# Second layer of a two-layer metaformer block: three scans a step become two, and GpSimd adds the carried states to the drive

## The chip, the cores and the metric

The kernel runs on one core of one Trainium2 chip. The metric is device time in microseconds: 1571.74 us is the median of three timed runs, which lie between 1571.59 and 1573.79 us. The profile below comes from one more execution of the same program.

## The reference, cut to what matters

The program has two layers, each a convolution with a state-space scan and then a quantised feed-forward block. The change touches only the state-space part (Mamba) of the second layer. For each of 4 batches there are 4096 positions, 96 channels and 16 states per channel:

```
A  = -exp(A_log)
dt = softplus(dt_r @ dt_w + dt_b)
def step(h, inp):                       # over the 4096 positions
    da = exp(dt_t[..., None] * A)
    h  = da * h + (dt_t * x_t)[..., None] * B_t[:, None, :]
    y  = einsum('bdn,bn->bd', h, C_t)
    return (h, y)
```

`da` is called the decay here, and the product `dt_t * x_t * B_t` the drive.

## The kernel before, in words

The whole program is written engine by engine: each engine has its own instruction list in a fixed order, and semaphores tie the lists together. There is no scheduler. The phases follow one another; the change lies in `mid1_phase`, which takes 690 of the 1573 us.

**Tiling.** A unit is 512 positions of one batch. There are 8 stretches of 512 positions times 4 batches, so 32 units (`UNITS`). Unit u + 4 continues unit u: it is the same batch, one stretch later. A unit has four steps; step k = 4u + n takes states 4n to 4n + 3 (for `state` the index is k modulo 16). One step works on [128, 3, 512] tiles: a partition holds one of 4 states and one of 32 channels, and the 3 rows (`J`) are the three groups of 32 channels.

**A step.** GpSimd multiplies the drive (`drive(k)`, tile `m_ub`, three buffers). ScalarE computes the decay row by row (`decay(k)`, three `Exp` activations into `m_qa`, which lies in PSUM and has a single buffer). VectorE scans row by row (`scans(k)`, three instructions, tile `m_h`, three buffers), each with its carried state `state[:, k % 16, j]` as initial value. ScalarE copies the three last columns of `m_h` into `state` (`keep(k)`). VectorE multiplies `m_h` by the C rows that TensorE has spread over the partitions (`times_c`, tile `m_g`), and TensorE sums over the states into `m_qy`.

Since `m_qa` has one buffer, `decay(k + 1)` writes row j only after the scan of row j of step k has read it: the semaphore `scanned` counts the scans.

**Order.** Each engine runs `turns(step)`: for t from -5 to 32 and s from 0 to 3 it calls its own `step(t, s, 4t + s)`. So the position in the list says what comes before what on an engine. ScalarE does `decay(k + 1)` and `keep(k)` in each turn, and behind them:

- s = 1: `y_evict(t - 1)` and `window(t + 4, t + 3)`: a table load, four Silu activations (`m_xa`, `m_gt`, `m_sz`, `m_xm`), a table load
- s = 2: `tail_of`, `u_of(t + 4)` (copies `m_qm` to `m_acc`), `middle(t + 2)`
- s = 3: `softplus(t + 3)` between two table loads
- s = 0: `rows_out(t + 2)` (copies `m_bcr` and `m_cp` out of PSUM)

GpSimd does `drive(k + 2)` in each turn; at s = 2 it puts `du_of(t + 2)` (tile `m_dldu`) ahead of it and `outputs(t - 1)` (tile `m_yo`) behind it; at s = 0 `rest_of(t + 2)` comes behind it (tile `m_rest`, which waits for ScalarE's `rows_out`), at s = 3 `least_of(t + 2)` (tile `m_cp`). Both of these are preceded by `alone(...)`, which waits until all earlier work of GpSimd is complete. VectorE does `scans(k)` and then `times_c(k - 1)`. SyncE issues all loads and stores of the phase.

Below, k = 4t + 1, 4t + 2, ... name the steps by the turn in which VectorE scans them. The start of a step is the start of its first scan.

Of the kernel before, what the change touches and what calls it, by code (L numbers as in the profile page):

```python
# [1288 lines left out]
def mid1_phase(nc, D, G, sems, past):  # L1289

    with ExitStack() as scope:
# [339 lines left out]
        def _(act):  # L1631

            def window(a, b):
# [105 lines left out]
            def keep(k):  # L1739
                if not steps(k):  # L1740
                    return
                act.wait_ge(scanned, 3 * k + 3)
                nc.scalar.activation(state[:, k % NS, :], h[k % 3][:, :, CH - 1], ACT.Identity).then_inc(kept, 1)

            def step(t, s, k):
                decay(k + 1)
# [406 lines left out]
```

## Time and profile before

| | us |
|---|---|
| median of three runs | 1571.74 |
| profiled execution, its own time | 1574.98 |
| span of that execution | 1573.1 |
| first scan of the phase to its last product by C | 731.69 to 1420.1 |
| VectorE busy in the whole span | 1204.5 (77%) |
| ScalarE busy | 1105.6 (70%) |
| GpSimd busy | 942.6 (60%) |
| TensorE busy, matrix multiplications | 1182.8 (75%) |
| mean granted clock of TensorE, share of full | 0.786 |

The span is what the hardware profiler recorded; the execution's own time is 1.9 us more. Busy shares are over the whole program, of which the phase at stake is less than half. A duration in a row is the length of one instruction's record. Two instructions of one engine that follow each other without a wait overlap a little in the records, so the distance from start to start is what an instruction takes of its engine. In a timeline, the brackets tell how long the engine was idle before a row and which instruction released it.

### The profile page before, as it was taken

How to read it: one execution, taken by the hardware profiler on the slowest of the kernel's cores; microseconds unless marked ns; L12 is line 12 of the kernel's file. 1: busy time of each engine (PE TensorE's matmuls, PEld its weight loads, DVE VectorE, ACT ScalarE, POOL GpSimd, SP SyncE). 2: the span in 40 equal slices, each digit the busy share in tenths (PEclk: the TensorE clock that was granted, in tenths of full speed). 3: DMA queues.
4: the chain of work that ended last, by engine and by line, in shares of the span. 5: the costliest groups of instructions: out<-in, count | busy, mean ns of one | idle time of the engine just before them, and what ended most of it. 6: DMA issues, size and time to landing. Idle time of an engine off the chain costs nothing. (4 is left out here: it accounts for less than half of the span.)

```text
span 1573.1 us, 14685 instructions
## 1 busy us (share of the span) xinstructions
PE 1182.8 (75%) x3828; PEld 434.9 (28%) x3828; DVE 1204.5 (77%) x1195; ACT 1105.6 (70%) x1643; POOL 942.6 (60%) x493
## 2 busy tenths in 40 slices
PE   3999926656553777777888888888888888555995
PEld 2344301111111555522222222222222222002563
DVE  1555738989892767603999999999999999992775
ACT  2577356767651777648888888888889898741664
POOL 2500039999994333216888888889888888950000
PEclk8999955555555999978888888888888888555997
DMA  5444381200002233218888777787777886726572
GB/s 148 114 144 120 92 179 42 103 4 38 17 25 89 76 101 96 78 47 203 188 187 185 179 171 180 180 188 179 172 175 181 183 189 152 161 46 130 125 177 56
DMA packets 136431, 200.56 MB, mean 127 GB/s; under 512 B 26739, under 2 KB 68770, under 8 KB 135564
## 3 DMA queue, kind: packets, MB, share of 16 engines
q1 hardware_dynamic: 133740, 196.15, 51.1%
q10 hardware_dynamic: 2160, 2.61, 0.7%
q0 software_dynamic: 448, 0.85, 0.2%
q8 instruction: 32, 0.52, 0.1%
q14 instruction: 51, 0.42, 0.1%
HBM read 145.93 MB, written 53.63 MB: 127 GB/s over the span
## 5 line engine op out<-in xcount | busy, mean ns | idle before, releaser
L1776 DVE TENSOR_TENSOR_SCAN m_h<-m_qa,m_state,m_ub 128x512 f32<-128x512 f32 x384 | 464.3, 1265 | 63.3 <-POOL m_ub L1363 56.6
L1363 POOL TENSOR_TENSOR m_ub<-m_dlb,m_bt 128x1536 f32<-128x1536 f32 x128 | 440.5, 3442 | 16.8 <-DMA m_dlb<-scratch_dldu 6.5
L1727 ACT ACTIVATE m_qa<-m_dlb,k_a 128x512 f32<-128x512 f32 x384 | 250.8, 681 | 54.6 <-DVE m_h L1776 50.7
L1787 DVE TENSOR_TENSOR m_g<-m_h,m_qc 128x1536 f32<-128x1536 f32 x128 | 221.8, 1733 | 10.1 <-DVE m_h L1776 8.6
L1084 POOL TENSOR_TENSOR b_u<-b_dl,b_z 128x1024 f32<-128x1024 f32 x48 | 124.6, 2596 | 154.8 <-DMA b_z<-scratch_z 150.4
L1570 PE MATMUL m_qm<-m_xa,k_u_taps 96*96 96x512 f32 x192 | 156.2, 981 | 30.3 <-ACT m_sz L1655 29.6
L1609 PE MATMUL m_qy<-m_g,k_seld 128*32 128x512 f32 x768 | 162.8, 716 | 0.0
L949 PE MATMUL b_qb<-b_bc,k_pack_sel 96*128 96x512 bf16 x96 | 58.9, 614 | 101.1 <-DVE b_u L1031 92.7
L1095 POOL TENSOR_TENSOR b_y<-b_y,b_g 128x1024 f32<-128x1024 f32 x48 | 130.1, 2710 | 4.0 <-DVE b_g L1053 4.0
L1592 PE MATMUL m_qc<-m_cp,k_selc 112*128 112x512 bf16 x128 | 53.6, 419 | 98.8 <-DVE m_g L1787 98.8
L1385 POOL TENSOR_TENSOR m_rest<-m_bcr,m_cp 16x512 f32<-16x512 f32 x32 | 36.9, 1152 | 105.8 <-ACT m_cp L1696 76.0
L1031 DVE TENSOR_TENSOR b_u<-b_u,b_qb 128x512 f32<-128x512 f32 x96 | 65.4, 682 | 40.3 <-PE b_qb L949 27.3
L1524 PE MATMUL m_qf<-m_cva,k_conv 113*96 113x504 f32 (+1 forms) x192 | 91.2, 612 | 5.0 <-PEq L1115 5.0
L991 ACT ACTIVATE b_qa<-b_dl,b_a 128x1024 f32<-128x1024 f32 x48 | 53.6, 1118 | 57.8 <-DVE b_h L1042 57.6
L530 PE MATMUL n_q<-a_cv,k_conv 113*96 113x504 f32 (+1 forms) x192 | 91.4, 613 | 1.8 <-DVE a_acc L549 1.8
L1570 PEld LDWEIGHTS m_qm<-m_xa,k_u_taps 96*96 96x96 f32 x192 | 47.0, 264 | 140.7 <-issue 139.2
L1042 DVE TENSOR_TENSOR_SCAN b_h<-b_qa,b_h,b_u 128x1024 f32<-128x1024 f32 x36 | 84.4, 2344 | 0.0
L549 DVE SCALAR_TENSOR_TENSOR a_acc<-a_low,k_pack_d,n_q 96x512 f32<-96x512 f32 x32 | 23.8, 743 | 57.8 <-PE n_q L530 33.2
L940 PE MATMUL b_qdt<-b_dt,b_wdt 75*128 75x512 bf16 x96 | 51.4, 625 | 21.0 <-DMA b_dt<-in_ones 14.9
L984 ACT ACTIVATE b_dl<-b_qdt 128x512 f32<-128x512 f32 x96 | 52.1, 595 | 20.7 <-PE b_qdt L940 19.0
L1053 DVE TENSOR_TENSOR b_g<-b_h,b_qc 128x512 f32<-128x512 f32 x96 | 65.3, 681 | 0.8 <-PE b_qc L949 0.8
L1592 PEld LDWEIGHTS m_qc<-m_cp,k_selc 112*128 112x128 bf16 x128 | 13.0, 102 | 187.8 <-issue 187.8
(186 smaller groups left out, 2356.3 us busy)
## 6 DMA issues: line engine op xcount, KB each, us to landing
m_dlb<-scratch_dldu SPq DMA_DIRECT2D x128, 384.0 KB, 10.0
m_bt<-scratch_brow SPq DMA_DIRECT2D x128, 256.0 KB, 5.9
scratch_dldu<-m_dldu SPq DMA_DIRECT2D x32, 384.0 KB, 3.1
scratch_z<-a_z SPq DMA_DIRECT2D x24, 256.0 KB, 6.3
b_z<-scratch_z SPq DMA_DIRECT2D x3, 2048.0 KB, 11.7
scratch_y<-b_y SPq DMA_DIRECT2D x12, 512.0 KB, 2.6
c_y<-scratch_y SPq DMA_DIRECT2D x16, 384.0 KB, 3.4
scratch_gate<-m_gt SPq DMA_DIRECT2D x32, 192.0 KB, 3.6
```

Of the source, the lines that this page charges most:

```text
L530: last = self.nc.tensor.matmul(out[:, :, o], self.pairs[:, tap, :], src[:, :, i], start=(tap == 1), stop=(tap == 2))
L1042: nc.vector.tensor_tensor_scan(h[s][:, way], q_a[s][:, way], u[s][:, way], carried, ALU.mult, ALU.add).then_inc(scanned, 1)
L1084: nc.gpsimd.tensor_tensor(by_column(u[s][:], col), by_column(dl[i % DL][:], col), seen(z[j % 2][:], col, piece), ALU.mult).then_inc(u_read ...
L1095: nc.gpsimd.tensor_tensor(part, part, by_column(g[i % 2][:], col), ALU.add).then_inc(added, 1)
L1363: nc.gpsimd.tensor_tensor(ub[k % 3][:], dlb[u % 2][:, J:2 * J, :], bcast(bt[u % 2][:, n, :], J), ALU.mult).then_inc(ub_ready, 1)
L1524: nc.tensor.matmul(out[:, :, o], G["conv1"][:, tap, :], src[:, :, i], start=(tap == 1), stop=False)
L1570: last = nc.tensor.matmul(q_m[:], G["u_taps"][:, k, :], xa[v % HIST][:, k:k + CH], start=(k == 0), stop=(k == 2))
L1592: nc.tensor.matmul(q_c[:], G["selc"][:, 4 * n:4 * n + 4, :], cp[u % 4][:], start=True, stop=True).then_inc(c_mm, 1)
L1609: last = nc.tensor.matmul(q_y[32 * j:32 * j + 32, :], G["seld"][:], g[k % 2][:, j, :], start=(n == 0), stop=(n == 3))
L1727: nc.scalar.activation(q_a[:, j, :], dlb[u % 2][:, j, :], ACT.Exp, scale=G["a1"][:, j, n:n + 1]).then_inc(da, 1)
L1776: nc.vector.tensor_tensor_scan(h[k % 3][:, j, :], q_a[:, j, :], ub[k % 3][:, j, :], state[:, k % NS, j:j + 1], ALU.mult, ALU.add).then_inc ...
L1787: nc.vector.tensor_tensor(g[k % 2][:], h[k % 3][:], bcast(q_c[:], J), ALU.mult).then_inc(read, 1)
```

## The change

Three things change in `mid1_phase`.

1. The second and third scan of a step become one over 1024 columns, rows 1 and 2 end to end, with the constant 0.0 as initial value. For the recurrence to start afresh in each row, column 0 of the decay rows 1 and 2 is held at zero (cleared once, and the `Exp` of these rows now writes columns 1 to 511), and the carried state enters as an addition to column 0 of the drive: decay at column 0 times the carried state.
2. That addition is prepared and made by GpSimd with help of ScalarE: `edges(u)` multiplies dt at column 0 by A for all four steps of a unit (128x8), ScalarE's `edge_decay(u)` takes `Exp` of it, `carry_of(u)` multiplies by the states (128x8), and `join(k)` adds two columns to the drive of step k (128x2, in place). `join(k + 1)` stands behind `drive(k + 2)` in the turn. VectorE's scans now wait for the join (`ub_ready`), no longer for the drive alone (`ub_made`). The last loads that wait for `ub_ready` (`load_rows`) wait for the join too.
3. ScalarE's `u_of(t + 4)` moves from s = 2 to s = 3, ahead of `softplus`. The table loads back to the log/exp table are left out in turns with t below -1.

```
             def drive(k):
...
                 if k >= 3:
-                    pool.wait_ge(scanned, 3 * (k - 3) + 3)
+                    pool.wait_ge(scanned, 2 * (k - 3) + 2)
                 nc.gpsimd.tensor_tensor(ub[k % 3][:], dlb[u % 2][:, J:2 * J, :], bcast(bt[u % 2][:, n, :], J),
-                                        ALU.mult).then_inc(ub_ready, 1)
+                                        ALU.mult).then_inc(ub_made, 1)
+
+            def edges(u):
...
+                pool.wait_ge(dlb_loaded[u % 2], 64 * (u // 2 + 1))
+                if u >= 1:
+                    pool.wait_ge(carried, u)
+                nc.gpsimd.tensor_tensor(edge[:], bcast(dlb[u % 2][:, 1:J, 0], 4),
+                                        G["a1"][:, 1:J, :].rearrange("p j n -> p n j"), ALU.mult).then_inc(edged, 1)
+
+            def carry_of(u):
...
+                pool.wait_ge(edge_da, u + 1)
+                if u >= 4:
+                    pool.wait_ge(kept, 4 * (u - 4) + 4)
+                at = 4 * (u % B)
+                nc.gpsimd.tensor_tensor(carry[u % 2][:], edge[:], state[:, at:at + 4, 1:J], ALU.mult).then_inc(carried, 1)
+
+            def join(k):
...
+                u, n = divmod(k, 4)
+                pool.wait_ge(ub_made, k + 1)
+                pool.wait_ge(carried, u + 1)
+                first = ub[k % 3][:, 1:J, 0]
+                nc.gpsimd.tensor_tensor(first, first, carry[u % 2][:, n, :], ALU.add).then_inc(ub_ready, 1)
...
             def step(t, s, k):                      # GpSimd
                 if s == 2:
                     du_of(t + 2)
+                if s == 2:
+                    edges(t + 1)
                 drive(k + 2)
+                if s == 3:
+                    carry_of(t + 1)
+                join(k + 1)
                 if s == 2:
                     outputs(t - 1)
                 if s == 0:
                     alone(k + 3, t + 2, t - 1)
                     rest_of(t + 2)
...
                 for j in range(J):                  # ScalarE, decay
 
                     if k >= 1:
-                        act.wait_ge(scanned, 3 * (k - 1) + j + 1)
-                    nc.scalar.activation(q_a[:, j, :], dlb[u % 2][:, j, :], ACT.Exp,
+                        act.wait_ge(scanned, 2 * (k - 1) + (1 if j == 0 else 2))
+                    elif j == 1:
+                        act.wait_ge(cleared, 1)
+                    at = 0 if j == 0 else 1
+                    nc.scalar.activation(q_a[:, j, at:CH], dlb[u % 2][:, j, at:CH], ACT.Exp,
                                          scale=G["a1"][:, j, n:n + 1]).then_inc(da, 1)
+
+            def edge_decay(u):
...
+                act.wait_ge(edged, u + 1)
+                nc.scalar.activation(edge[:], edge[:], ACT.Exp).then_inc(edge_da, 1)
...
             def step(t, s, k):                      # ScalarE
                 decay(k + 1)
                 keep(k)
+                if s == 2:
+                    edge_decay(t + 1)
                 if s == 1:
                     y_evict(t - 1)
-                    window(t + 4, t + 3)
+                    window(t + 4, t + 3, t)
                 if s == 2:
                     tail_of(t + 5)
-                    u_of(t + 4)
                     middle(t + 2)
                 if s == 3:
-                    softplus(t + 3)
+                    u_of(t + 4)
+                    softplus(t + 3, t)
...
-                for j in range(J):                  # VectorE, scans
-                    dve.wait_ge(da, 3 * k + j + 1)
-                    nc.vector.tensor_tensor_scan(h[k % 3][:, j, :], q_a[:, j, :], ub[k % 3][:, j, :],
-                                                 state[:, k % NS, j:j + 1], ALU.mult, ALU.add).then_inc(scanned, 1)
+                dve.wait_ge(da, 3 * k + 1)
+                nc.vector.tensor_tensor_scan(h[k % 3][:, 0, :], q_a[:, 0, :], ub[k % 3][:, 0, :],
+                                             state[:, k % NS, 0:1], ALU.mult, ALU.add).then_inc(scanned, 1)
+
+                dve.wait_ge(da, 3 * k + 3)
...
+                rows = (x[:, 1:J, :].rearrange("p j t -> p (j t)") for x in (h[k % 3], q_a, ub[k % 3]))
+                nc.vector.tensor_tensor_scan(*rows, 0.0, ALU.mult, ALU.add).then_inc(scanned, 1)
```

GpSimd's list before the change, from a `least_of` (`m_cp2`) over the drive of step 4t + 2 (the one that `m_parted` precedes), `rest_of` and the drive of step 4t + 3 to the turn s = 3; the buffer of `m_ub` is the step modulo 3:

```order
351 L1395 TENSOR_TENSOR m_cp2<-m_rest,m_cp2 16x512 [waits m_middle_out,m_du_ready,m_c_mm,m_ub_ready,m_y_ready]
352 L1363 TENSOR_TENSOR m_ub0<-m_dlb1,m_bt1 128x1536 [waits m_scanned,m_parted]
353 L1385 TENSOR_TENSOR m_rest<-m_bcr3,m_cp3 16x512 [waits m_top_out,m_parted,m_du_ready,m_middle_out,m_ub_ready,m_y_ready]
354 L1363 TENSOR_TENSOR m_ub1<-m_dlb1,m_bt1 128x1536 [waits m_scanned,m_rest_out]
355 L1412 TENSOR_TENSOR m_dldu1<-m_dldu1,m_xm3 96x512 [waits m_delta]
356 L1363 TENSOR_TENSOR m_ub2<-m_dlb0,m_bt0 128x1536 [waits m_scanned,m_dlb_loaded0,m_bt_loaded0]
357 L1406 TENSOR_TENSOR m_yo0<-m_yq,m_sz2 96x512 [waits m_y_stored0,m_sz_ready,m_y_out]
```

The same place in GpSimd's list after the change (in a unit whose buffers carry other numbers; line 1394 is `join`, 1375 `edges`):

```order
418 L1427 TENSOR_TENSOR m_cp1<-m_rest,m_cp1 16x512 [waits m_du_ready,m_middle_out,m_ub_ready,m_c_mm,m_ub_made,m_y_ready]
419 L1365 TENSOR_TENSOR m_ub2<-m_dlb0,m_bt0 128x1536 [waits m_scanned,m_parted]
420 L1394 TENSOR_TENSOR m_ub1<-m_ub1,m_carry0 128x2 [waits m_carried,m_ub_made]
421 L1417 TENSOR_TENSOR m_rest<-m_bcr2,m_cp2 16x512 [waits m_top_out,m_du_ready,m_parted,m_ub_ready,m_middle_out,m_ub_made,m_y_ready]
422 L1365 TENSOR_TENSOR m_ub0<-m_dlb0,m_bt0 128x1536 [waits m_scanned,m_rest_out]
423 L1394 TENSOR_TENSOR m_ub2<-m_ub2,m_carry0 128x2 [waits m_carried,m_ub_made]
424 L1444 TENSOR_TENSOR m_dldu0<-m_dldu0,m_xm2 96x512 [waits m_delta]
425 L1375 TENSOR_TENSOR m_edge<-m_dlb1,k_a1 128x8 [waits m_carried,n_squared]
426 L1365 TENSOR_TENSOR m_ub1<-m_dlb1,m_bt1 128x1536 [waits m_scanned,n_squared,n_log]
427 L1394 TENSOR_TENSOR m_ub0<-m_ub0,m_carry0 128x2 [waits m_carried,m_ub_made]
428 L1438 TENSOR_TENSOR m_yo1<-m_yq,m_sz1 96x512 [waits a_zeroed,m_sz_ready,m_y_out]
```

The drive of a step (419, `m_ub2`) is finished by its join only at 423, behind `rest_of` (421) and the next drive (422); the join of 422's buffer is 427, behind `du_of`, `edges` and a further drive.

ScalarE's list before the change, from the end of the window (s = 1) over s = 2 and s = 3 to `rows_out` (s = 0):

```order
914 L1662 ACT_TABLE_LOAD
915 L1727 ACTIVATE m_qa<-m_dlb0,k_a1 128x512 [waits m_scanned] x3
916 L1743 ACTIVATE m_state<-m_h2 128x3 [waits m_scanned]
917 L1673 ACTIVATE m_xa2<-m_xa3 96x2 [waits m_u_mm,m_xa_ready]
918 L1682 ACTIVATE m_acc<-m_qm 96x512 [waits m_xm_ready,m_u_mm]
919 L1704 ACTIVATE m_cp2<-m_rest 16x512 [waits m_c_mm,m_rest_out]
920 L1727 ACTIVATE m_qa<-m_dlb1,k_a1 128x512 [waits m_scanned,m_dlb_loaded1]
921 L1727 ACTIVATE m_qa<-m_dlb1,k_a1 128x512 [waits m_scanned] x2
922 L1743 ACTIVATE m_state<-m_h0 128x3 [waits m_scanned]
923 L1710 ACT_TABLE_LOAD
```

And the same stretch after the change:

```order
961 L1700 ACT_TABLE_LOAD
962 L1769 ACTIVATE m_qa<-m_dlb0,k_a1 128x512 [waits m_scanned]
963 L1769 ACTIVATE m_qa<-m_dlb0,k_a1 128x511 [waits m_scanned] x2
964 L1793 ACTIVATE m_state<-m_h2 128x3 [waits m_carried,m_scanned]
965 L1776 ACTIVATE m_edge<-m_edge 128x8 [waits m_edged]
966 L1711 ACTIVATE m_xa2<-m_xa3 96x2 [waits m_u_mm,m_xa_ready]
967 L1742 ACTIVATE m_cp2<-m_rest 16x512 [waits m_c_mm,m_rest_out]
968 L1769 ACTIVATE m_qa<-m_dlb1,k_a1 128x512 [waits m_scanned,n_squared]
969 L1769 ACTIVATE m_qa<-m_dlb1,k_a1 128x511 [waits m_scanned] x2
970 L1793 ACTIVATE m_state<-m_h0 128x3 [waits m_carried,m_scanned]
971 L1720 ACTIVATE m_acc<-m_qm 96x512 [waits m_xm_ready,m_u_mm]
972 L1748 ACT_TABLE_LOAD
```

The copy to `m_acc` has moved behind the next three decay rows and their state copy, and the small `Exp` of `m_edge` is new.

## Rows read from the trace of the kernel before

**Rows 1.** The page: the engines' busy time, and the group of the scans.
```profile
PE 1182.8 (75%) x3828; PEld 434.9 (28%) x3828; DVE 1204.5 (77%) x1195; ACT 1105.6 (70%) x1643; POOL 942.6 (60%) x493
...
L1776 DVE TENSOR_TENSOR_SCAN m_h<-m_qa,m_state,m_ub 128x512 f32<-128x512 f32 x384 | 464.3, 1265 | 63.3 <-POOL m_ub L1363 56.6
```

**Rows 2.** Phase's window: length; PE, PEld, DVE, ACT, POOL busy; clock; DMA share; GB/s.
```profile
727.00:1428.00 701.00, 568.76 (x1581) 148.37 (x1579) 668.80 (x512) 591.09 (x954) 584.33 (x252) 0.80 0.73 169
```

**Rows 3.** Timeline of VectorE (start, length, instruction, count, idle before), five steps.
```profile
1015.38 3.63 DVE L1776 TENSOR_TENSOR_SCAN m_h<-m_qa,m_state,m_ub 128x512 f32<-128x512 f32 x3
1018.92 1.73 DVE L1787 TENSOR_TENSOR m_g<-m_h,m_qc 128x1536 f32<-128x1536 f32 x1
1020.57 3.63 DVE L1776 TENSOR_TENSOR_SCAN m_h<-m_qa,m_state,m_ub 128x512 f32<-128x512 f32 x3
...
1026.19 3.63 DVE L1776 TENSOR_TENSOR_SCAN m_h<-m_qa,m_state,m_ub 128x512 f32<-128x512 f32 x3 [0.35 <-ACT m_qa L1727]
1030.79 1.75 DVE L1787 TENSOR_TENSOR m_g<-m_h,m_qc 128x1536 f32<-128x1536 f32 x1 [0.96 <-DVE m_h L1776]
1032.46 3.63 DVE L1776 TENSOR_TENSOR_SCAN m_h<-m_qa,m_state,m_ub 128x512 f32<-128x512 f32 x3
```

**Rows 4.** Timeline of ScalarE in the same stretch.
```profile
1019.04 0.69 ACT L1727 ACTIVATE m_qa<-m_dlb,k_a 128x512 f32<-128x512 f32 x1 [0.48 <-DVE m_h L1776]
...
1025.37 1.91 ACT L1727 ACTIVATE m_qa<-m_dlb,k_a 128x512 f32<-128x512 f32 x3
...
1029.05 0.59 ACT L1682 ACTIVATE m_acc<-m_qm 96x512 f32<-96x512 f32 x1 [1.53 <-PE m_qm L1570]
...
1032.25 0.21 ACT L1743 ACTIVATE m_state<-m_h 128x3 f32<-128x3 f32 x1
...
1035.67 1.91 ACT L1727 ACTIVATE m_qa<-m_dlb,k_a 128x512 f32<-128x512 f32 x3
1037.74 0.59 ACT L1692 ACTIVATE m_bcr<-m_qg 32x512 f32<-32x512 f32 x1
1038.24 0.57 ACT L1696 ACTIVATE m_cp<-m_qg 16x512 bf16<-16x512 f32 x1
```

**Rows 5.** Timeline of GpSimd in the same stretch, from `rest_of` on.
```profile
1039.13 1.15 POOL L1385 TENSOR_TENSOR m_rest<-m_bcr,m_cp 16x512 f32<-16x512 f32 x1 [3.22 <-DVE m_h L1776]
1040.36 3.44 POOL L1363 TENSOR_TENSOR m_ub<-m_dlb,m_bt 128x1536 f32<-128x1536 f32 x1
1043.76 1.26 POOL L1412 TENSOR_TENSOR m_dldu<-m_dldu,m_xm 96x512 f32<-96x512 f32 x1
1044.98 3.44 POOL L1363 TENSOR_TENSOR m_ub<-m_dlb,m_bt 128x1536 f32<-128x1536 f32 x1
```

**Rows 6.** The first layer's scans, by line (ns min/median/max, first and last start).
```profile
L1042 DVE TENSOR_TENSOR_SCAN b_h<-b_qa,b_h,b_u x36: 2343/2344/2347, 231.5 to 471.7; 128x1024 f32<-128x1024 f32 x36
L1042 DVE TENSOR_TENSOR_SCAN b_h<-b_qa,b_u x12: 2282/2283/2291, 226.6 to 457.1; 128x1024 f32<-128x1024 f32 x12
```

**Rows 7.** GpSimd's groups by shape (busy us, mean ns): its shortest with elementwise work.
```profile
L1143 POOL TENSOR_TENSOR c_ys<-c_ysq 128x256 f32<-128x256 f32 x16 | 11.6, 724 | 83.1 <-ACT c_ysq L1238 83.1
...
L231 POOL COPY k_wdt<-raw 32x16 f32<-32x16 f32 x6 | 1.0, 188 | 0.1
...
L1342 POOL MEMSET m_xa<- 96x2 f32 x5 | 0.2, 96 | 28.5 <-POOLq L1115 28.5
```

**Rows 8.** Timeline of TensorE: the C rows that the late product of rows 3 reads.
```profile
1030.32 0.38 PE L1592 MATMUL m_qc<-m_cp,k_selc 112*128 112x512 bf16 x1
```

**Rows 9.** Timeline of GpSimd at the head of the phase: the first two drives.
```profile
728.17 6.82 POOL L1363 TENSOR_TENSOR m_ub<-m_dlb,m_bt 128x1536 f32<-128x1536 f32 x2 [6.48 <-DMA m_dlb<-scratch_dldu]
```

**Rows 10.** Timeline of the queue of SyncE: the first unit's store of the drive.
```profile
710.28 0.40 SPq L1456 DMA_DIRECT2D scratch_dldu<-m_dldu  x1
```

**Rows 11.** Timeline of VectorE: scans of steps 3 and 119.
```profile
745.60 3.62 DVE L1776 TENSOR_TENSOR_SCAN m_h<-m_qa,m_state,m_ub 128x512 f32<-128x512 f32 x3
...
1370.78 3.63 DVE L1776 TENSOR_TENSOR_SCAN m_h<-m_qa,m_state,m_ub 128x512 f32<-128x512 f32 x3
```

More of the change, by code:

```diff
@@ L1308, in mid1_phase @@
         state = m.sb("m_state", [P, NS, J])
+        edge = m.sb("m_edge", [P, 4, J - 1])
+        carry = [m.sb(f"m_carry{r}", [P, 4, J - 1]) for r in range(2)]
         q_a = m.ps("m_qa", [P, J, CH])
@@ L1314, in mid1_phase @@
          xa_ready, gt_ready, sz_ready, xm_ready, tail, u_out, bc_out, top_out, rest_out, middle_out, parted, da, kept,
-         du_ready, ub_ready, delta, scanned, read, y_out, y_ready) = (
+         du_ready, ub_ready, delta, scanned, read, y_out, y_ready, ub_made, edged, edge_da, carried, cleared) = (
             m.sem(f"m_{n}") for n in (
@@ L1318, in mid1_phase @@
                 "xa_ready", "gt_ready", "sz_ready", "xm_ready", "tail", "u_out", "bc_out", "top_out", "rest_out", "middle_out", "parted", "da", "kept",
-                "du_ready", "ub_ready", "delta", "scanned", "read", "y_out", "y_ready"))
+                "du_ready", "ub_ready", "delta", "scanned", "read", "y_out", "y_ready", "ub_made", "edged", "edge_da", "carried", "cleared"))
         cv_loaded, gt_stored, dldu_stored, dlb_loaded, bt_loaded, y_stored = (
@@ L1361, in drive @@
                 if k >= 3:
-                    pool.wait_ge(scanned, 3 * (k - 3) + 3)
+                    pool.wait_ge(scanned, 2 * (k - 3) + 2)
                 nc.gpsimd.tensor_tensor(ub[k % 3][:], dlb[u % 2][:, J:2 * J, :], bcast(bt[u % 2][:, n, :], J),
-                                        ALU.mult).then_inc(ub_ready, 1)
+                                        ALU.mult).then_inc(ub_made, 1)
+            def edges(u):
+                if not exists(u):
+                    return
+                pool.wait_ge(dlb_loaded[u % 2], 64 * (u // 2 + 1))
[4 more added lines that the diff above has]
+            def carry_of(u):
+                if not exists(u):
+                    return
+                pool.wait_ge(edge_da, u + 1)
[4 more added lines that the diff above has]
+            def join(k):
+                if not steps(k):
+                    return
+                u, n = divmod(k, 4)
[3 more added lines that the diff above has]
+                nc.gpsimd.tensor_tensor(first, first, carry[u % 2][:, n, :], ALU.add).then_inc(ub_ready, 1)
             lo, mid, top = (slice(at, at + NS) for at in C_PARTS)
@@ L1373, in alone @@
                 if drives > 0:
-                    pool.wait_ge(ub_ready, min(drives, 4 * UNITS))
+                    pool.wait_ge(ub_made, min(drives, 4 * UNITS))
+                if drives > 1:
+                    pool.wait_ge(ub_ready, min(drives - 1, 4 * UNITS))
                 pool.wait_ge(du_ready, products)
@@ L1631, in _, with window @@
         def _(act):
-            def window(a, b):
+            def window(a, b, t):
                 if not (exists(a) or exists(b)):
@@ L1704, in middle, with softplus @@
                 nc.scalar.activation(cp[v % 4][64:64 + NS, :], rest[64:64 + NS, :], ACT.Identity).then_inc(middle_out, 1)
-            def softplus(v):
+            def softplus(v, t):
                 if not exists(v):
@@ L1741, in keep @@
                     return
[L1742 removed]
+                act.wait_ge(scanned, 2 * k + 2)
+                if k >= NS:
+                    act.wait_ge(carried, (k - NS) // 4 + 5)
                 nc.scalar.activation(state[:, k % NS, :], h[k % 3][:, :, CH - 1], ACT.Identity).then_inc(kept, 1)
@@ L1763, in _ @@
         def _(dve):
+            nc.vector.memset(q_a[:, 1:J, 0], 0.0).then_inc(cleared, 1)
             dve.wait_ge(zeroed, NZ)
```

12 lines of the change are left out of this document (9 added, 3 removed).

## The prediction

> **What bounds the kernel now.** I read the page first, then the busy time of the phase's window, then the timelines of VectorE, ScalarE and GpSimd over one unit, and last the order of GpSimd's list before and after. On the page VectorE has the most work and the scans are its largest group [rows 1]. In the window of the phase it is busy for 668.8 of 701 us, ScalarE for 591, GpSimd for 584 [rows 2]. The reader is to see two things in this: VectorE sets the floor, and the two others have only some 15% of slack, so that an order in their lists can bind although their sum doesn't.
>
> The timeline shows it. From one set of scans to its product is 3.54 us (1.18 us a scan), from the product to the next scans 1.65: a step takes VectorE 5.19 us, a unit of four 20.76 [rows 3]. Yet from step 3 to step 119, 29 units, the mean is (1370.78 - 745.60) / 29 = 21.56 us [rows 11]. The missing 0.8 us is in two places. First, the scans of step 4t + 3 start at 1026.19, 10.81 after those of 4t + 1, where two steps take 10.38. They start 0.82 behind the start of the first decay row at 1025.37, with which ScalarE's window ends [rows 3, 4]. So the window decides: last scan of 4t + 1, third decay row (3.66 behind the start of that step), state copy, window, decay of 4t + 3. Second, one product comes 1.05 late (4.60 behind its scans where 3.54 is usual): its C rows left TensorE at 1030.32 + 0.38 [rows 3, 8].
>
> **The change on VectorE alone.** A scan of 1024 columns takes 2.344 us with an initial value from memory and 2.283 with a constant [rows 6]. A record is about 0.08 longer than the distance to the next start (1.26 to 1.18, 1.73 to 1.65), so the long scan costs 2.20. A step: 1.18 + 2.20 + 1.65 = 5.03, 0.16 less, 20.12 a unit. Over 128 steps that would be 20 us. It holds only if nothing else is late.
>
> **What it does to the order of the others.** I count from the start of the scans of step 4t + 3 (0), in a unit in which nothing comes from before.
>
> ScalarE: the decay rows 1 and 2 of the next step both need the end of the long scan. They start at 1.18 + 2.28 + 0.05 = 3.51, where 0.05 is a little over what passes between the end of the scans (1015.38 + 3.63) and the decay row at 1019.04 [rows 3, 4]. The second follows 0.62 later (three take 1.91, one 0.67), the state copy 0.65 behind it: 4.78. Behind that stands `u_of`, new here, 0.61 with its gap (0.59 in its row). Before, it waited 1.53 at s = 2, until 1029.05, that is 2.86 behind the scans of 4t + 3; it now stands at 4.99, so that wait goes. From the state copy at 1032.25 to the decay rows at 1035.67 are 3.42 (two table loads, softplus), to the copy of `m_cp` at 1038.24 another 2.57, to `m_rest` on GpSimd another 0.89 [rows 4, 5]. So `rest_of` starts at 4.78 + 0.61 + 3.42 + 2.57 + 0.89 = 12.27. It stood at 12.94 before (1039.13 - 1026.19): moving `u_of` gains here. The small `Exp` of the edges costs about one state copy, 0.2, at s = 2, and is off this path.
>
> GpSimd: `rest_of` 1.23 (1039.13 to 1040.36), then `drive(4t + 7)` 3.40 (to 1043.76) [rows 5]. Only behind it does `join(4t + 6)` come: 12.27 + 1.23 + 3.40 = 16.90. VectorE wants step 4t + 6 at three steps, 15.09. Before, that drive was complete a whole drive earlier and needed nothing behind `rest_of`. Here is the new wait: the drive is ready, but its two added columns are queued behind work that waits for ScalarE.
>
> The trace has no join. The nearest rows of GpSimd: a memset of two columns 0.10, a copy of 16 columns 0.19, an elementwise operation with two inputs over 256 columns 0.72 [rows 7]; the 512 columns of `m_dldu` take 1.26 [rows 5], so that from 256 to 512 a straight line meets zero columns at 0.19. I take 0.19, and keep 0.10 and 0.72 as ends. The row shows 0.19 for a tiny copy. [...] No run here shows a two-input operation that small.
>
> So scans of 4t + 6 start at 16.90 + 0.19 + 0.05 = 17.14, 2.05 late. Scans of 4t + 7: VectorE itself allows 17.14 + 5.03 = 22.17. GpSimd: join 0.19, `du_of` 1.22, edges 0.19, drive 3.40, join 0.19, 0.05 from 16.90 on: 22.14. ScalarE's window: step 4t + 5 starts at 10.06; its third decay row now at 4.13 instead of 3.66, so the window allows 10.06 + 10.81 + 0.47 = 21.34. The largest counts: a unit takes 22.17. TensorE's late C rows are covered: they came 1030.79 - 1026.19 = 4.60 behind a scan that the window had released, and that scan is now 0.8 later than the window allows.
>
> The other small operations (`carry_of`, the joins at s = 0 and s = 3) have room: behind 22.17 come `outputs` 1.2, drive 3.4, carry and join 0.5, done at 27.3 for step 4t + 8, due at 27.2; the next join at 32.1, due at 32.2. These are just in time. Loads: they are issued about 1 to 2 us later, since they wait for the join; the units are longer too, so I cost them at nothing. If that cover went, GpSimd would wait at `edges` for `m_dlb`.
>
> **Sum.** 29 units at 22.17 instead of 21.56: +17.7; the last of them lacks `u_of`: -0.6. Tail: the last 8 steps have no work of later units on ScalarE and run at 5.03: -1.3. Head: the table loads left out (1.28 each) shorten ScalarE's fill, but the first store of the drive is issued at 710.28 with no wait for GpSimd before it [rows 10], and the first `m_dlb` lands at 728.1 as before: nothing. Then the first scan needs edges, two drives instead of one, carry and join: 728.17 + 0.19 + 6.80 + 0.27 + 0.24 = 735.67 [rows 9]. Step 1: `least_of` 1.23, drive 3.40, join: 740.6. Step 2 waits for `rest_of`, which ScalarE releases at 735.67 + 3.51 + 0.62 + 0.65 + 0.21 + 0.50 + 0.89 = 742.0; 1.23 + 3.40 + 0.24 later 746.9. Step 3: 751.9, where it was 745.60 [rows 11]: +6.3. Together +22.1. The profiled execution took 1574.98 us itself (span 1573.1), so 1597.1 for such an execution; it lay 3.2 above the median of the runs, and against the median the sum gives 1571.74 + 22.1 = **1594 us**.
>
> With 0.10 for the small operations, a unit is 22.08, the sum +19, time 1591. With 0.72, the path through `du_of` and edges decides: 16.90 + 3 x 0.72 + 1.22 + 3.40 + 0.05 = 23.73, that is +62 for the 29 units and some +9 in the head: 1641.
>
> **Rivals.**
> - *VectorE's floor decides* (faster). For it: VectorE is the busiest engine and is bound in 95% of the phase. Against it: ScalarE's window already delays one step per unit, and GpSimd's order adds 2 us. Time: 29 x (20.12 - 21.56) = -41.8, tail -1.3, head +5.2 (three steps of 5.03 behind 735.67): 1534.
> - *The joins slip in without binding, and the window decides* (no change to slightly slower). It would need `rest_of` to run 2 us earlier than its rows. A unit takes 21.34, and up to 0.35 more where TensorE's lateness comes in every third: 29 x (-0.22 to +0.13), head +5.2, tail -1.3: 1569 to 1579.
> - *Small operations on GpSimd are dear*: the same queue, with 0.45 us or more each. From about 0.2 the path over `du_of` decides, and each further 0.1 costs 29 x 0.3 = 9 us: over 1617 from 0.45 on, 1641 at 0.72.
> - *The long scan is no cheaper than two* (the change doesn't do what it says): a step takes 5.19, the unit 22.33, time 1600. The rows of the first layer, with a decay in PSUM as well, speak against it. It is inside the range.
>
> **Chances.** Forecast (GpSimd's join behind `rest_of` binds, small operations below 0.45): 0.78, of which the last rival takes 0.05. Dear small operations: 0.10. Window decides: 0.06. VectorE's floor: 0.06. About 0.2% (3 us) is what a measurement of this kernel can tell from no change. Slower: 0.78 + 0.10 + half of 0.06 = 0.91, less 0.02 for chains that I have not seen: 0.89. Same 0.04, faster 0.07. Range 1583 to 1618: below, the bound 1591 less a quarter of a microsecond per unit for my readings of gaps; above, small operations of 0.45.
>
> **What would show it.** In the profile after: the long scan at 2.28; the scans of steps 4t + 2 start some 7.1 us behind those of 4t + 1, released by GpSimd's join, and the join sits behind a drive behind `m_rest`; the next step 5.0 behind; units of 22.2; the first scan some 4 us later; the idle time before the scans, released by GpSimd, about 2 us x 30. ScalarE waits for VectorE at rows 1 and 2 of most steps. Wrong would be the forecast if the scans of 4t + 2 start 5.03 behind those of 4t + 1, if units take under 21.6, or if the joins' records are longer than 0.3.

## The result, and the profile after

The changed kernel takes 1592.61 us (median of four runs, 1591.91 to 1594.18), the kernel before 1572.76 in the same comparison: ratio 1.0122, 95% interval 1.0095 to 1.0149. It is slower by 20 us. The profiled execution has a span of 1590.3 us.

The page of the changed kernel, its busy line and the groups of the phase (columns as in [rows 1]):

```profile
PE 1187.9 (75%) x3828; PEld 436.1 (27%) x3828; DVE 1185.0 (75%) x1068; ACT 1099.8 (69%) x1670; POOL 973.2 (61%) x685
...
L1769 ACT ACTIVATE m_qa<-m_dlb,k_a 128x511 f32<-128x511 f32 (+1 forms) x384 | 250.3, 681 | 107.8 <-DVE m_h L1835 88.7
L1835 DVE TENSOR_TENSOR_SCAN m_h<-m_qa,m_ub 128x1024 f32<-128x1024 f32 x128 | 289.6, 2263 | 0.0
L1828 DVE TENSOR_TENSOR_SCAN m_h<-m_qa,m_state,m_ub 128x512 f32<-128x512 f32 x128 | 163.6, 1278 | 100.4 <-POOL m_ub L1394 100.4
```

VectorE has less to do (1185.0 us instead of 1204.5) and the long scan is as cheap as forecast. But in front of the first scan of a step there are 100.4 us of idle time, all released by the join (line 1394); 55.0 of them are the fill of the phase, so 45 us fall on the other 31 waits. Before, these waits were 63.3 us with 53.7 in the fill [rows 1]. ScalarE's decay rows now wait for the long scan for 88.7 us.

The timeline of VectorE over one unit, steps 4t + 3 to 4t + 7 (answers to [rows 3]):

```profile
1016.69 1.27 DVE L1828 TENSOR_TENSOR_SCAN m_h<-m_qa,m_state,m_ub 128x512 f32<-128x512 f32 x1
1017.88 2.26 DVE L1835 TENSOR_TENSOR_SCAN m_h<-m_qa,m_ub 128x1024 f32<-128x1024 f32 x1
1020.29 1.75 DVE L1845 TENSOR_TENSOR m_g<-m_h,m_qc 128x1536 f32<-128x1536 f32 x1
1021.96 1.27 DVE L1828 TENSOR_TENSOR_SCAN m_h<-m_qa,m_state,m_ub 128x512 f32<-128x512 f32 x1
...
1026.98 1.28 DVE L1828 TENSOR_TENSOR_SCAN m_h<-m_qa,m_state,m_ub 128x512 f32<-128x512 f32 x1
...
1033.74 1.28 DVE L1828 TENSOR_TENSOR_SCAN m_h<-m_qa,m_state,m_ub 128x512 f32<-128x512 f32 x1 [1.66 <-POOL m_ub L1394]
...
1038.77 1.28 DVE L1828 TENSOR_TENSOR_SCAN m_h<-m_qa,m_state,m_ub 128x512 f32<-128x512 f32 x1
```

The same stretch on ScalarE, from the decay rows 1 and 2 of step 4t + 4 to the copy of `m_cp` (answers to [rows 4]):

```profile
1020.18 1.30 ACT L1769 ACTIVATE m_qa<-m_dlb,k_a 128x511 f32<-128x511 f32 x2 [0.77 <-DVE m_h L1835]
1021.50 0.21 ACT L1793 ACTIVATE m_state<-m_h 128x3 f32<-128x3 f32 x1
1021.62 0.58 ACT L1720 ACTIVATE m_acc<-m_qm 96x512 f32<-96x512 f32 x1
...
1027.97 0.57 ACT L1734 ACTIVATE m_cp<-m_qg 16x512 bf16<-16x512 f32 x1
```

And on GpSimd, from `rest_of` to the join of step 4t + 7 (answers to [rows 5]):

```profile
1028.89 1.15 POOL L1417 TENSOR_TENSOR m_rest<-m_bcr,m_cp 16x512 f32<-16x512 f32 x1 [2.15 <-ACT m_cp L1734]
1030.12 3.44 POOL L1365 TENSOR_TENSOR m_ub<-m_dlb,m_bt 128x1536 f32<-128x1536 f32 x1
1033.52 0.19 POOL L1394 TENSOR_TENSOR m_ub<-m_ub,m_carry 128x2 f32<-128x2 f32 x1
1033.66 1.26 POOL L1444 TENSOR_TENSOR m_dldu<-m_dldu,m_xm 96x512 f32<-96x512 f32 x1
1034.89 0.21 POOL L1375 TENSOR_TENSOR m_edge<-m_dlb,k_a 128x8 f32<-128x8 f32 x1
1035.06 3.44 POOL L1365 TENSOR_TENSOR m_ub<-m_dlb,m_bt 128x1536 f32<-128x1536 f32 x1
1038.46 0.19 POOL L1394 TENSOR_TENSOR m_ub<-m_ub,m_carry 128x2 f32<-128x2 f32 x1
```

The reader is to follow one chain through the three: the long scan of step 4t + 3 ends at 1020.14; decay rows at 1020.18; state copy, `m_acc`, softplus, the next decay, `m_cp` at 1027.97; `m_rest` at 1028.89, 12.20 behind the scans of 4t + 3; the drive of step 4t + 7 at 1030.12; only then, at 1033.52, the join that the scans of 4t + 6 at 1033.74 wait for. GpSimd itself stood idle for 2.15 us ahead of `m_rest`, although the drive that this join completes had been made: it starts at 1023.13, 3.45 us long, a row that is left out here.

At the head of the phase, GpSimd and then VectorE (answers to [rows 9]):

```profile
727.84 0.21 POOL L1375 TENSOR_TENSOR m_edge<-m_dlb,k_a 128x8 f32<-128x8 f32 x1 [8.07 <-DMA m_dlb<-scratch_dldu]
728.01 6.80 POOL L1365 TENSOR_TENSOR m_ub<-m_dlb,m_bt 128x1536 f32<-128x1536 f32 x2
734.77 0.20 POOL L1385 TENSOR_TENSOR m_carry<-m_edge,m_state 128x8 f32<-128x8 f32 x1
735.11 0.19 POOL L1394 TENSOR_TENSOR m_ub<-m_ub,m_carry 128x2 f32<-128x2 f32 x1
```

```profile
735.40 1.28 DVE L1828 TENSOR_TENSOR_SCAN m_h<-m_qa,m_state,m_ub 128x512 f32<-128x512 f32 x1 [55.03 <-POOL m_ub L1394]
```

Two whole drives now lie ahead of the first scan, which starts 3.7 us later than before although `m_dlb` landed 0.3 earlier.

### The profile page after: what moved, and what is told of

Its sections match the earlier page's. It is cut to its first block and busy times, and to the rows that moved or that the text cites. A ratio compares the mean times of both kernels' runs of the same rounds, so it can differ in the third digit from the quotient of the medians.

```text
span 1590.3 us, 15114 instructions
## 1 busy us (share of the span) xinstructions
PE 1187.9 (75%) x3828; PEld 436.1 (27%) x3828; DVE 1185.0 (75%) x1068; ACT 1099.8 (69%) x1670; POOL 973.2 (61%) x685
## 5 line engine op out<-in xcount | busy, mean ns | idle before, releaser
L1769 ACT ACTIVATE m_qa<-m_dlb,k_a 128x511 f32<-128x511 f32 (+1 forms) x384 | 250.3, 681 | 107.8 <-DVE m_h L1835 88.7
L1835 DVE TENSOR_TENSOR_SCAN m_h<-m_qa,m_ub 128x1024 f32<-128x1024 f32 x128 | 289.6, 2263 | 0.0
L1828 DVE TENSOR_TENSOR_SCAN m_h<-m_qa,m_state,m_ub 128x512 f32<-128x512 f32 x128 | 163.6, 1278 | 100.4 <-POOL m_ub L1394 100.4
L1607 PE MATMUL m_qm<-m_xa,k_u_taps 96*96 96x512 f32 x192 | 159.7, 1001 | 43.9 <-ACT m_sz L1692 43.2
L940 PE MATMUL b_qdt<-b_dt,b_wdt 75*128 75x512 bf16 x96 | 51.4, 625 | 21.2 <-DMA b_dt<-in_ones 15.1
```

What stands on the lines that cost most here:

```text
L1607: last = nc.tensor.matmul(q_m[:], G["u_taps"][:, k, :], xa[v % HIST][:, k:k + CH], start=(k == 0), stop=(k == 2))
L1769: nc.scalar.activation(q_a[:, j, at:CH], dlb[u % 2][:, j, at:CH], ACT.Exp, scale=G["a1"][:, j, n:n + 1]).then_inc(da, 1)
L1828: nc.vector.tensor_tensor_scan(h[k % 3][:, 0, :], q_a[:, 0, :], ub[k % 3][:, 0, :], state[:, k % NS, 0:1], ALU.mult, ALU.add).then_inc(sca ...
L1835: nc.vector.tensor_tensor_scan(*rows, 0.0, ALU.mult, ALU.add).then_inc(scanned, 1)
```

## The experiments

Each was compared with the kernel before on the same chip; the chip differs between groups of runs, so runs of different groups are compared by their ratios and by their units. A "unit" is the distance between the scans of step 4t + 3 of two neighbouring units in the profile. The window's chain is the time from the scans of 4t + 1 to those of 4t + 3 when ScalarE's window releases them.

**e1: the join first.** In GpSimd's turn:

```
-                drive(k + 2)
                 if s == 3:
                     carry_of(t + 1)
                 join(k + 1)
+                drive(k + 2)
```

> The changed kernel, but in each turn GpSimd does the join of step k + 1 ahead of the drive of step k + 2 (carry_of ahead of both). Theory (the join is late only because it is queued behind rest_of and a whole drive): the scans of 4t + 2 start 5.03 us behind those of 4t + 1, released by nothing; a unit falls from 22.12 to between 21.3 (ScalarE's window, 0.82 behind the decay row that ends it) and 21.7 (where TensorE's C rows are late, now not hidden); the head is some 4.5 us shorter, since the first join no longer waits for two drives. Time 1563 to 1573. Rival 1 (GpSimd is simply too loaded by six small operations a unit, or they slow the drives): units stay at 22.1, time 1587 to 1593. Rival 2 (VectorE's floor is near once the join is early): units of 20.1, time about 1530.

Measured: 1587.77 us (1580.09 to 1592.38), ratio 1.0105 (1.0057 to 1.0152). The mechanism is as the theory has it: no scan waits for a join any more behind the fill, and the scans of 4t + 2 follow 5.02 behind those of 4t + 1. Step 3 starts at 744.14 instead of 751.61; 3.4 us of that is an earlier start of the phase in this execution (first `m_edge` at 724.47 instead of 727.84), and 4.1 are the shorter head. But the units did not fall to 21.3. From step 11 (787.46) to step 107 (1319.53) they are 532.07 / 24 = 22.17 on average, 21.6 and 22.75 in turn. VectorE of e1 in a long one:

```profile
1091.41 1.28 DVE L1828 TENSOR_TENSOR_SCAN m_h<-m_qa,m_state,m_ub 128x512 f32<-128x512 f32 x1
...
1097.65 1.28 DVE L1828 TENSOR_TENSOR_SCAN m_h<-m_qa,m_state,m_ub 128x512 f32<-128x512 f32 x1 [1.14 <-ACT m_qa L1769]
...
1102.45 1.75 DVE L1845 TENSOR_TENSOR m_g<-m_h,m_qc 128x1536 f32<-128x1536 f32 x1 [1.33 <-issue]
1104.12 1.28 DVE L1828 TENSOR_TENSOR_SCAN m_h<-m_qa,m_state,m_ub 128x512 f32<-128x512 f32 x1
```

TensorE of e1 ahead of that product:

```profile
1095.05 5.40 PE L1607 MATMUL m_qm<-m_xa,k_u_taps 96*96 96x512 f32 x6 [0.95 <-ACT m_sz L1692]
1100.25 1.89 PE L1619 MATMUL m_qg<-m_xm,k_wdt 97*128 97x512 f32 x2
1101.96 0.40 PE L1629 MATMUL m_qc<-m_cp,k_selc 112*128 112x512 bf16 x1
```

The window sets the scans at 1097.65 (1.14 idle), and then the product waits for its C rows, which leave TensorE at 1102.36. They stand behind `m_qm` and `m_qg`, that is, behind `dt_of`. The following step starts 6.47 behind where 5.02 is usual: 1.45 us lost, 0.32 in the next unit. So the joins had hidden a second bound of the same size as themselves, and the forecast of this run missed it. What is gained lies in the head: the medians differ by 4.8 us, and the intervals of the two ratios overlap. (The profiled execution, 1580.09, is the fastest of the four.)

**e2: no carried states for rows 1 and 2.** `edges`, `edge_decay`, `carry_of` and `join` are left out, and the drive increments `ub_ready`:

```
                 drive(k + 2)
-                if s == 3:
-                    carry_of(t + 1)
-                join(k + 1)
```

Rows 1 and 2 therefore start each unit from zero.

> The changed kernel without edges, edge_decay, carry_of and join: the drive itself releases the scans. It leaves out the carried states of rows 1 and 2 in the sums (row 0 keeps its own). Theory: all that the joins cost is their place in the queue, so this run should come out with the run that makes the joins first, within 3 us, at 1560 to 1571, with units of 21.3 to 21.7. Rival (the small operations cost by themselves, by load on GpSimd or ScalarE): this run is 10 us or more faster than the one with the joins first.

Measured: 1584.99 us (1582.48 to 1589.22), ratio 1.0095 (1.0062 to 1.0128). It is within 3 us of e1, as the theory has it, with the same pattern of units (21.6 and 22.75); the absolute time missed for the same reason as in e1. From step 11 to step 107 the units are 22.16 on average, in e1 22.17. So the six small operations a unit cost nothing by themselves. The long scan alone, with nothing added on GpSimd, is slower than three short scans in this order of work.

**e3: `u_of` back at s = 2.**

```
                     tail_of(t + 5)
+                    u_of(t + 4)
                     middle(t + 2)
                 if s == 3:
-                    u_of(t + 4)
                     softplus(t + 3, t)
```

> The changed kernel with u_of back at s = 2 on ScalarE, ahead of middle. By the working of the prediction, u_of then leaves the path from the scans of 4t + 3 to rest_of (0.61 us), but it waits for TensorE at s = 2, which may push the next decay rows by up to 0.4. Theory (that path sets the unit): units of 21.5 to 21.9 instead of 22.12, time 1575 to 1587. Rival (the move of u_of was what kept the loss small, since rest_of stood at 12.94 before): rest_of at 12.9 behind the scans of 4t + 3, units of 22.8, time about 1611.

Measured: 1593.83 us (1590.21 to 1594.63), ratio 1.0144 (1.0105 to 1.0182). Neither theory holds: units are 22.16 on average (step 3 at 752.44, step 111 at 1350.89), as with the change. In the unit from 1017.86, `m_acc` waited 1.12 us for TensorE at s = 2, and `m_rest` came 12.53 behind; in the units between it came 12.04 behind, in the changed kernel 12.20 to 12.37 in nearly all. So what left the path at s = 3 came back in every other unit as the wait, and on average `m_rest` stands where it did. Moving `u_of` was neutral.

**e4: three more small operations ahead of each join.**

```
+                for r in range(3):
+                    nc.gpsimd.tensor_tensor(spare[:, k, r, :], carry[u % 2][:, n, :], carry[u % 2][:, n, :], ALU.add)
                 first = ub[k % 3][:, 1:J, 0]
```

> The changed kernel with three more operations of 128x2 on GpSimd ahead of each join, into tiles of their own that nobody reads. Each should take 0.15 us from start to start. Theory (the path from rest_of to the scans of 4t + 3 runs over two joins, du_of and edges, with only 0.07 us less than the path over VectorE): a unit grows by about 0.83 (two sets of 0.45 less 0.07), to 22.95, time about 1617 (24 for the units, 1.5 for the head). Rival (only the join of 4t + 2 matters, and VectorE's own step behind it): a unit grows by 0.45, time about 1606. Rival (GpSimd has slack, its small operations are hidden): time stays at 1591.

Measured: 1619.39 us (1616.01 to 1621.72), ratio 1.0313 (1.0265 to 1.0362). Units of 22.88 nearly everywhere, 0.76 more by the mean (22.885 against 22.122) where 0.83 was expected. The three take 0.49 us together:

```profile
1057.51 0.49 POOL L1395 TENSOR_TENSOR m_spare<-m_carry 128x2 f32<-128x2 f32 x3
```

The rival with one join on the path (0.45) is out, and so is slack on GpSimd: `m_rest` still starts 12.20 behind the scans of 4t + 3. The path from `rest_of` to the scans of 4t + 7 runs over both joins, and of the 0.90 us that GpSimd carries there in addition, 0.76 are paid. This run shows most directly which path sets the changed kernel's time.

**e5 and e6: the C rows ahead of `dt_of`.** On TensorE at s = 2, in e1's kernel (e5) and in the kernel before (e6):

```
                     u_of(t + 4)
+                    c_of(k)
                     dt_of(t + 3)
...
-                c_of(k)
+                if s != 2:
+                    c_of(k)
```

> The kernel with the joins first, and on TensorE at s = 2 the C rows (c_of) ahead of dt_of instead of behind it. Theory (once the joins are early, a unit is ScalarE's window, 11.26 us for two steps, plus two steps of 5.02, plus what the C rows are late, 1.45 and 0.32 us in turn): the lateness goes, since dt_of took 0.9 to 1.7 us ahead of them; units of 21.3 instead of 22.18, time about 23 us below the kernel with the joins first, 1563 to 1568. Rival (TensorE's half clock shifts with the unit and makes the C rows late anyway): less than 10 us.

> The kernel before, with the same swap of c_of and dt_of alone. Theory: the kernel before lost 1.05 and 0.18 us to late C rows in two of three units, 0.41 a unit; units fall from 21.56 to 21.2 (10.81 for the window, 10.38 for two steps), time about 10 to 12 us below before. Rival: no change, since the clock pattern moves.

Measured: e5 1563.06 us (1560.51 to 1564.35), ratio 0.9933 (0.9912 to 0.9955). No product waits for C rows any more and the units are 21.30, every fourth up to 0.24 longer. VectorE of e5, steps 4t + 2 and 4t + 3:

```profile
1040.26 1.27 DVE L1830 TENSOR_TENSOR_SCAN m_h<-m_qa,m_state,m_ub 128x512 f32<-128x512 f32 x1
...
1046.49 1.28 DVE L1830 TENSOR_TENSOR_SCAN m_h<-m_qa,m_state,m_ub 128x512 f32<-128x512 f32 x1 [1.13 <-ACT m_qa L1771]
```

e6 1559.67 us (1555.29 to 1564.4), ratio 0.9908 (0.9874 to 0.9943), units of 21.20. Both came out as expected. So with the order mended in both kernels (in e5 the joins and the C rows, in e6 the C rows, as it has no joins), the long scan (21.30) is still no better than three scans (21.20).

**e7 and e8: `y_evict` behind `rows_out`**, at s = 0, on ScalarE; e7 on top of e5, e8 on top of e6.

```
                 if s == 1:
-                    y_evict(t - 1)
                     window(t + 4, t + 3, t)
...
                 if s == 0:
                     rows_out(t + 2)
+                    y_evict(t - 1)
```

> The kernel with the joins first and c_of ahead of dt_of, and ScalarE's y_evict moved from ahead of the window (s = 1) to behind rows_out (s = 0), where ScalarE waits for the long scan anyway. Theory (the window's chain sets the unit): it is 0.61 shorter, 10.65, units of 20.7, about 17 us less than with the swap alone: 1546 to 1551. Rival (VectorE's floor of 20.1 plus other waits is close): less gain, but never below 1530.

> The kernel before with both reorderings (c_of ahead of dt_of, y_evict behind rows_out), three scans a step as before. Theory: the window then allows 10.2 for two steps, under the 10.38 that VectorE needs, so VectorE's floor decides: units of 20.76, time 1547 to 1551. So the long scan with its joins would be worth at most a few us over it (20.7 against 20.76).

Measured: e7 1543.38 us (1541.01 to 1545.57), ratio 0.9807 (0.977 to 0.9844), units of 20.59. The window still decides, by 0.42 us of idle time a unit. e8 1554.26 us (1550.27 to 1554.73), ratio 0.9869 (0.9825 to 0.9914), units of 20.76, with the scans waiting for 1.1 us in all behind the fill. That is the floor of three scans, and the first place where the change's cheaper step is worth something. VectorE of e7, step 4t + 3:

```profile
1013.51 1.28 DVE L1830 TENSOR_TENSOR_SCAN m_h<-m_qa,m_state,m_ub 128x512 f32<-128x512 f32 x1 [0.42 <-ACT m_qa L1771]
```

**e9: `keep(4t + 1)` behind the window**, on top of e7.

```
-                keep(k)
+                if s != 1:
+                    keep(k)
...
                 if s == 1:
                     window(t + 4, t + 3, t)
+                    keep(k)
```

> The fastest so far (joins first, c_of ahead of dt_of, y_evict behind rows_out), and ScalarE's state copy keep(4t + 1) moved behind the window. Theory (the window's chain still decides, 10.54 for two steps where VectorE needs 10.05): the chain is 0.13 to 0.33 shorter, units of 20.25 to 20.45 instead of 20.59, 4 to 9 us less: 1534 to 1540. Rival (something waits for that copy, as the scans of 4t + 4 do): no gain or a loss.

Measured: 1540.91 us (1539.29 to 1545.55), ratio 0.9798 (0.9773 to 0.9823), units of 20.55, only 0.04 less. The expectation was wrong, and ScalarE's list says why: the copy moved from ahead of the window to behind it, but still stands ahead of the decay row that the scans wait for. ScalarE of e9:

```profile
1013.92 0.21 ACT L1795 ACTIVATE m_state<-m_h 128x3 f32<-128x3 f32 x1
1014.03 1.90 ACT L1771 ACTIVATE m_qa<-m_dlb,k_a 128x512 f32<-128x512 f32 x3
```

**e10: the change with rows 1 and 2 scanned apart.** The joins and all orders are those of the change; only the long scan is split.

```
-                rows = (x[:, 1:J, :].rearrange("p j t -> p (j t)") for x in (h[k % 3], q_a, ub[k % 3]))
-                nc.vector.tensor_tensor_scan(*rows, 0.0, ALU.mult, ALU.add).then_inc(scanned, 1)
+                for j in range(1, J):
+                    dve.wait_ge(da, 3 * k + j + 1)
+                    nc.vector.tensor_tensor_scan(h[k % 3][:, j, :], q_a[:, j, :], ub[k % 3][:, j, :],
+                                                 0.0, ALU.mult, ALU.add).then_inc(scanned, 1)
```

> The changed kernel with rows 1 and 2 scanned by two instructions again (initial value 0.0, the carried state still through the join): the joins and their place without the long scan. Theory (the path over ScalarE, rest_of, drive and join sets the unit, and the long scan makes it 0.4 longer, since the decay rows 1 and 2 start only at its end): rest_of starts at about 11.9 behind the scans of 4t + 3 instead of 12.2, units of 21.8 instead of 22.12, although VectorE works 0.04 us a step more: time about 1584. Rival (the loss comes from the long scan alone): time near before, 1572.

Measured: 1576.15 us (median of ten, 1569.07 to 1583.16), ratio 1.0025 (1.0005 to 1.0045). Direction as the theory, size more than it: units of 21.57. That is no longer than before (21.56), although the join still binds in each unit, mostly with 1.2 us of idle time: this path, without the long scan, happens to be as long as the window and the late C rows made the units before. What is left of the loss is in the head, where step 3 starts at 750.20 instead of 745.60. ScalarE of e10, behind scans that start at 1009.01:

```profile
1011.43 0.69 ACT L1769 ACTIVATE m_qa<-m_dlb,k_a 128x511 f32<-128x511 f32 x1 [0.36 <-DVE m_h L1835]
1012.55 0.69 ACT L1769 ACTIVATE m_qa<-m_dlb,k_a 128x511 f32<-128x511 f32 x1 [0.42 <-DVE m_h L1835]
1013.26 0.21 ACT L1793 ACTIVATE m_state<-m_h 128x3 f32<-128x3 f32 x1
```

and GpSimd's `m_rest`:

```profile
1020.65 1.15 POOL L1417 TENSOR_TENSOR m_rest<-m_bcr,m_cp 16x512 f32<-16x512 f32 x1 [1.65 <-DVE m_h L1828]
```

The state copy comes 4.25 behind the scans (1013.26 - 1009.01), in the changed kernel 4.81 (1021.50 - 1016.69); `m_rest` 11.64 against 12.20. Each row's scan releases its decay row while the next scan runs. The long scan releases two at once at its end, and ScalarE is 0.56 us later.

**e11: the third part alone**, `u_of` at s = 3 and the table loads left out, on the kernel before (the edits of item 3 of the change).

> The kernel before with the third part of the change alone: u_of at s = 3 ahead of softplus, and the table loads left out in turns below -1. Theory: neither lies on what decides in the kernel before (the window and the late C rows), so 1570 to 1574. Rival (u_of's wait for TensorE at s = 2 cost something in every unit): 10 us or more below before.

Measured: 1571.86 us (median of ten, 1568.3 to 1578.96), ratio 0.9996 (0.9975 to 1.0017), and the same pattern of 21.2, 21.4 and 22.3. Neutral, as the theory has it.

**e12: e7 with three scans**, the edit of e10 on top of e7.

> The kernel with the joins first, c_of ahead of dt_of and y_evict behind rows_out, but with rows 1 and 2 scanned by two instructions again (initial value 0.0). Theory (the long scan releases ScalarE's decay rows 1 and 2 together and late, so that the chain to the end of the window is 0.56 us longer than with three scans; VectorE itself saves only 0.05 us a step by it): the window's chain falls from 10.54 to about 10.0 for two steps, under the 10.14 that VectorE then needs, units of 20.28 instead of 20.59, time about 8 us less than with the long scan: 1533 to 1538. Rival (the long scan is worth its price once the order is mended): 1543 or more.

Measured: 1537.42 us (1535.09 to 1541.95), ratio 0.9782 (0.9759 to 0.9804). Units of 20.27 with no wait on VectorE in most, and 0.7 more in about every fifth. It is the fastest of all and beats both kernels. Under e7 it is 6 us by the medians, but on another chip and with overlapping intervals of the ratios; the units of the two traces, 20.45 against 20.57 on average from step 3 to step 119, say that it is faster by 3.5 us in these 29. VectorE's step is 5.07 us here, 5.19 before and 5.02 with the long scan: of the 0.17 us that the change saves, 0.12 come from the constant initial value and 0.05 from joining two scans. VectorE of e12, the first scans of steps 4t + 3 and 4t + 7, one unit without a wait:

```profile
999.49 1.27 DVE L1830 TENSOR_TENSOR_SCAN m_h<-m_qa,m_state,m_ub 128x512 f32<-128x512 f32 x1
...
1019.77 1.27 DVE L1830 TENSOR_TENSOR_SCAN m_h<-m_qa,m_state,m_ub 128x512 f32<-128x512 f32 x1
```

## Why the prediction was right, step by step

- **The step on VectorE.** Forecast 5.03 us, measured 5.02 (1021.96 to 1026.98). The long scan takes 2.26 to 2.27, not 2.28.
- **ScalarE's chain to `rest_of`.** Forecast 12.27 behind the scans of 4t + 3, measured 12.20: the copy to `m_acc` starts 0.12 behind the state copy, not 0.21. The 12.94 that the prediction read for the kernel before is the longest of three: 12.20, 12.93 and 12.65 take turns there. So the gain of 0.67 that it saw in moving `u_of` is that of the longest. With the move alone (e11) `m_rest` stands at 11.74 to 12.15; with the long scan the move gains nothing on average (e3).
- **The small operation on GpSimd.** Forecast 0.19, measured 0.19 as a record and 0.14 from start to start (1033.52 to 1033.66). The two-input operation of two columns, for which there was no row, costs about what the copy of 16 columns did.
- **The new wait.** Forecast 17.14 from the scans of 4t + 3 to those of 4t + 6, measured 17.05 (1016.69 to 1033.74); the unit 22.17 against 22.12 on average over 29 units (751.61 to 1393.15). e1 shows that the place of the join causes the wait, e4 that the path runs over two joins. The idle time before the scans is 45 us behind the fill, not the 60 or so that the prediction named as a sign; the next point says why.
- **Late C rows are covered.** They were late again, mostly up to 0.88 us a unit and once 1.05, and delayed steps 4t + 4 and 4t + 5, but the next wait for the join shrank by as much (1.9 us of idle time in units without, 1.1 with). Only 0.1 to 0.2 leaked in the worst units, 0.35 in one.
- **Head and tail.** Step 3 forecast 6.3 us later, measured 6.0 (751.61 against 745.60). From step 119 to the last product 46.10 us instead of 47.61: 1.5 gained where 1.3 was forecast. The left-out table loads gave nothing at the first load of `m_dlb` that can be told from chance, as forecast: it landed 0.3 us earlier than before in the changed kernel, 1.5 in e11, and 3.4 apart in the changed kernel and e1, which are alike up to there.
- **The sum.** Forecast +22.1 (1594 us, range 1583 to 1618); from the two traces, last product to last product, 1439.25 - 1418.39 = 20.9; by the medians 19.9 (1592.61 us). Of the 1.2 between forecast and traces, 0.7 are in the units, 0.3 in the head and 0.2 in the tail.

What was wrong lies in the rivals, not in the forecast. "The window decides" was priced at 1569 to 1579, with at most 0.35 us a unit for late C rows, taken from [rows 8] and the kernel before. e1 measured 0.88 on average (1.45 and 0.32 in turn) and 1588 us. The product now comes 0.16 us earlier behind its scans, and TensorE's clock fell differently against the unit. So the join's place was only half of the explanation: with it mended, a unit is still 0.61 us longer than before. The window's chain (11.26 us instead of 10.81, less what two cheaper steps give back) makes 0.1 of that, the later C rows (0.88 instead of 0.41) nearly all the rest. e10 shows the other half: with the joins late but three scans, the loss is a fifth of the change's.

Set beside each other, the runs weigh the two parts. The long scan without late joins costs 0.95% (e2) or 1.05% (e1), late joins without the long scan 0.25% (e10), both together 1.22%. So the larger part hangs on the long scan. In the changed kernel it works by way of ScalarE's later decay rows: 22.12 against 21.57 in e10 is 0.55 us a unit, and `m_rest` is 0.56 later. With the joins first it works mostly by way of the C rows, and where these are mended too (e5 against e6) it costs 0.1 us a unit. The joins are the place at which VectorE pays for them in the changed kernel, and the window and the C rows the place once the joins are out of the way. The 0.17 us a step that the change saves on VectorE was not collected in the changed kernel, since VectorE waited in each unit before and after. Where it is not made to wait, three scans with a constant initial value (5.07 a step, e12) beat the long scan (5.02), because the latter's window chain is still 0.4 us too long (e7).

## What to carry to other kernels

A small operation that completes a tile for a critical reader should stand right behind what it needs in its engine's list, not behind the next large piece of work: here 0.19 us of work made its reader wait for up to 1.9 us a unit because of its place. But mending that alone shortened no unit here. Merging instructions saves their fixed part on one engine, but it also merges their releases; where a single-buffered tile is refilled piece by piece, look at when the refilling engine may start before counting the gain. And after a bound is removed, look for one of the same size behind it that it had hidden: here ScalarE's window and TensorE's order stood within 0.1 us of the first.

## What the runs showed of the hardware that was not expected

TensorE's granted clock goes between full (2.4 GHz) and half (1.2 GHz) in this phase, and its half stretches repeat with the pattern of the units. In the kernel before, three units (21.2, 21.4 and 22.3) repeat; with the joins first, two (21.6 and 22.75). With the joins first, the unit in which the C rows are latest is the one where `dt_of`, which stands ahead of them, runs at half clock: it takes 1.89 us there, and 1.02 in the next unit. TensorE of e1 in that next unit:

```profile
1117.80 5.10 PE L1607 MATMUL m_qm<-m_xa,k_u_taps 96*96 96x512 f32 x6 [1.60 <-ACT m_sz L1692]
1122.74 1.02 PE L1619 MATMUL m_qg<-m_xm,k_wdt 97*128 97x512 f32 x2
```

and the two stretches of `dt_of` as windows (start, end and length in us, then the busy time of PE, PEld, VectorE, ScalarE and GpSimd; the granted clock is the third number from the end, 0.50 and 1.00):

```profile
1100.25:1101.96 1.71, 1.71 (x4) 0.48 (x2) 0.86 (x1) 0.99 (x3) 1.71 (x1) 0.50 1.01 226
1122.74:1123.60 0.86, 0.86 (x4) 0.29 (x2) 0.86 (x1) 0.44 (x1) 0.86 (x1) 1.00 1.07 269
```

So TensorE was late by over 1 us at the critical place in every second unit instead of every third, and by 0.88 instead of 0.41 us a unit on average. That the place of the half stretches against the unit changed this is read from these rows and was not tried by itself; no run holds the clock at full. In the phase of e12 the mean granted clock is 0.88 of full, in the kernel before 0.80 [rows 2]; whether that is cause or effect of the shorter units was not tried.
